# An alignment and FP4 feed-forward kernel: the wait for the edge codes moved from the fill to the scan, and the second tile's order changed

**Profile.** One profiled execution on the slowest core, in us unless ns is written; L12 is line 12 of the kernel. 1 busy time (PEld: TensorE's weight loads), 2 busy tenths in 40 slices (PEclk: granted clock), 3 DMA queues, 4 the chain that ended last, 5 costly groups with the idle time before them and its releaser, 6 DMA issues. The chain is left out here.

```text
span 775.5 us, 13739 instructions; the slowest of 8 cores (772.5 to 775.5 us)
## 1 busy us (share of the span) xinstructions
PE 578.2 (75%) x3402; PEld 332.7 (43%) x3402; DVE 689.1 (89%) x4102; ACT 369.3 (48%) x1198; POOL 92.1 (12%) x112
## 2 busy tenths in 40 slices
PE   3874777777777777756555756666698799999998
PEld 2433444444444444433333434343243345455555
DVE  5788999999999999999999998989668988998493
ACT  3573555555555556665554554554132323433243
POOL 3430000000000000000000000000053534412111
PEclk9995555555555555555555555555599999999999
DMA  8122111111111111130000000000200000000000
GB/s 257 55 68 56 23 38 25 36 26 37 25 36 25 37 25 37 25 111 11 15 25 14 16 13 27 11 2 1 68 28 0 14 27 2 27 15 14 14 15 28
DMA packets 55613, 25.78 MB, mean 33 GB/s; under 512 B 44660, under 2 KB 45428, under 8 KB 55536
## 3 DMA queue, kind: packets, MB, share of 16 engines
q1 hardware_dynamic: 55536, 24.90, 12.8%
HBM read 19.66 MB, written 5.23 MB: 32 GB/s over the span
## 5 line engine op out<-in xcount | busy, mean ns | idle before, releaser
L658 PE MATMUL edge<-f_R,shift_back 64*64 64x2 f32 x632 | 117.3, 253 | 82.8 <-DVE f_R L602 81.8
L658 PEld LDWEIGHTS edge<-f_R,shift_back 64*64 64x64 f32 x632 | 90.0, 202 | 148.7 <-DVE f_R L602 148.7
L706 ACT ACTIVATE f_u<-edge,big_edge 64x2 f32<-64x2 f32 x316 | 81.5, 258 | 131.2 <-PE edge L658 128.9
L917 DVE TENSOR_TENSOR_SCAN b_N<-codes,b_N 64x33 f16<-64x33 f16 x636 | 136.4, 214 | 3.3 <-ACT codes L991 0.5
L1845 PE MATMUL m_gu<-wgu,m_xT 128*128 128x512 f16 (+1 forms) x576 | 123.0, 370 | 8.3 <-DVE m_h L1725 4.7
L991 ACT ACTIVATE codes<-edge,last_edge 64x2 f16<-64x2 f32 x316 | 83.2, 263 | 96.2 <-PE edge L961 93.0
L961 PE MATMUL edge<-b_N,shift_on 64*64 64x2 f16 x316 | 65.9, 209 | 77.2 <-DVE b_N L917 72.5
L602 DVE TENSOR_TENSOR_SCAN f_R<-f_u,f_Dr 64x17 f32<-64x17 f32 x636 | 111.6, 176 | 1.5 <-issue 0.2
L594 DVE TENSOR_TENSOR f_u<-f_R 64x16 f32<-64x16 f32 x636 | 102.3, 161 | 1.5 <-PEq L167 0.9
L961 PEld LDWEIGHTS edge<-b_N,shift_on 64*64 64x64 f16 x316 | 39.4, 125 | 113.9 <-DVE b_N L917 111.8
L1845 PEld LDWEIGHTS m_gu<-wgu,m_xT 128*128 128x128 f16 x576 | 56.2, 100 | 67.8 <-DVE m_h L1725 5.7
(11 more groups left out here) (194 smaller groups left out, 1068.8 us busy)
## 6 DMA issues: line engine op xcount, KB each, us to landing
p_raw<-in_L_ffn_w_gate_dram SPq DMA_DIRECT2D x11, 256.0 KB, 2.8
p_raw<-in_L_ffn_w_up_dram SPq DMA_DIRECT2D x11, 256.0 KB, 2.7
f_Dr<-table SPq DMA_DIRECT2D x160, 16.0 KB, 1.8
d_xin<-in_x_dram SPq DMA_DIRECT2D x4, 512.0 KB, 8.0
table<-d_s SPq DMA_DIRECT2D x8, 256.0 KB, 2.0
p_raw<-in_L_ffn_w_down_dram SPq DMA_DIRECT2D x8, 256.0 KB, 2.6
m_craw<-in_ctx_dram SPq DMA_DIRECT2D x2, 1024.0 KB, 7.3
m_xin<-in_x_dram SPq DMA_DIRECT2D x8, 256.0 KB, 3.4
```

The source lines that it names most:

```text
L658: nc.tensor.matmul(edge[:, (s // 2) % 2, 0:2], c["shift_back"][:, :], R[:, r - 1:r + 1, CW], start=True, stop=True).then_inc(shifted, 1)
L706: nc.scalar.activation(u[:, at:at + 2, 0], edge[:, (s // 2) % 2, 0:2], ACT.Identity, bias=c["big_edge"][0:PD, 0:1]).then_inc(placed, 1)
L917: nc.vector.tensor_tensor_scan(N[:, rho, 0:1 + 2 * CW], codes.halves(SLOTS - 1 - done), N[:, (rho + 1) % BODY, 0:1 + 2 * CW], 1.0, ALU.is_ ...
```

**Starting point.**

| what | value |
|---|---|
| time, median of 3 runs | 777.83 us (776.9 to 777.91) |
| time of the profiled execution | 777.27 us |
| its span on the slowest core | 775.5 us (cores 772.5 to 775.5) |
| busy: VectorE, TensorE, ScalarE, GpSimd | 689.1, 578.2, 369.3, 92.1 us |
| granted TensorE clock, share of full speed, 340 to 560 us / 610 to 760 us | 0.50 / 0.99 |
| VectorE busy in 400 to 460 us | 56.36 of 60 us |
| TensorE busy in 610 to 760 us | 145.88 of 150 us |

**Task.**

```python
D = _pairwise_euclidean(small, large)          # ctx [512,512], layernorm(x) [512,512]
# R[i,j] = D[i,j] + min(R[i-1,j], R[i,j-1], R[i-1,j-1])
R = _dtw_cost(D)
i_idx, j_idx, valid = _backtrack(R, T_small, T_large)
expanded = jnp.zeros((T_large, d)).at[j_idx].add(small[i_idx] * valid[:, None])
...
def _L0_ffn_ref(x, w_gate, w_up, w_down):      # 512 -> 1408 -> 512
    gate = fp4_linear(x, w_gate)               # x and w quantised in blocks of 16
    y = fp4_linear(x, w_up)
    h = jax.nn.silu(gate) * y
    return fp4_linear(h, w_down)
x = x + _L0_xattn_ref(ctx_1024, _layernorm(x))
x = x + _L0_ffn_ref(_layernorm(x), L0_ffn_w_gate, L0_ffn_w_up, L0_ffn_w_down)
```

**Change tried.** On the way back, VectorE's wait for the edge codes of an even slot stands directly ahead of the scan and no longer ahead of that slot's counts and fill. In the feed-forward part, the third gate (g2) of tile 1 goes ahead of the normalisation and quantisation of tile 3's input; ScalarE copies the turned input of tile 2 before it writes the high part of the first hidden values, and no longer after; GpSimd splits the second context block at the end of tile 0 instead of in tile 1.

```diff
         for done in range(skipped, SLOTS):
             chunk, q = divmod(done, CH)
             rho = BODY - 1 - done % BODY
-            if done % 2 == 0:
-                dve.wait_ge(placed, done // 2)
             if q in count_rows(chunk):
                 counts(chunk - 1, COUNT_ROWS.index(q))
             fill.vector(dve, CHUNKS_ + chunk, 2 * q)
             if chunk >= EARLY_CHUNK and q not in COUNT_ROWS:
                 early.vector(dve, (chunk - EARLY_CHUNK) * (CH - 2) + q - (q > 1) - (q > 3) - 3, cnt, cnt_ready, cnt_out)
+            if done % 2 == 0:
+                dve.wait_ge(placed, done // 2)
             dve.wait_ge(row_done, done)
             nc.vector.tensor_tensor_scan(N[:, rho, 0:1 + 2 * CW], codes.halves(SLOTS - 1 - done),
...
-ORDERS[1] = "m h0 h1 h2 h3 h4 g0 h5 h6 g1 h7 E Z X0 X1 X2 X3 X4 g2 X5 X6 X7".split()
+ORDERS[1] = "m h0 h1 h2 h3 h4 g0 h5 h6 g1 h7 E g2 Z X0 X1 X2 X3 X4 X5 X6 X7".split()
...
                 box(3, 0, 3)
                 rstd_of(2)
                 split_ctx(0)
+                split_ctx(1)
                 return
             if inside(n, 1):
                 low(n + 1, qx, xhi, xlo)
-            if n == 1:
-                split_ctx(1)
             if inside(n, 3):
                 box(n + 3, (n + 3) // NT, (n + 3) % NT)
...
             silu(n, t, 1)
             if inside(n, -2):
                 ht_evac(act, n - 2, 1)
+            if n == 1:
+                xt_evac(2, 2)
             high(n - 1, qh, h_steps, h_turned, hhi)
             if inside(n, -2):
                 ht_evac(act, n - 2, 2)
             if inside(n, 2) and n > 1:
                 size_x(n + 2)
             if inside(n, 1):
-                xt_evac(n + 1, t + 1)
+                if n > 1:
+                    xt_evac(n + 1, t + 1)
             else:
                 size_chunk(0)
                 size_chunk(1)
```

**Outcome.** New time over old: 0.9947, so faster.

The kernel took 773.96 us (median) after the change against 777.66 us before; the ratio is 0.9947, with a 95% interval of 0.9937 to 0.9957. That is 0.5% faster, 3.7 us by the medians and 4.1 us by the ratio, where 14.5 us were forecast.

What follows compares the result with a forecast made beforehand. The prediction took the way back to be paced by the loop of edge codes through TensorE and ScalarE, with the fill in it. Terms: 777.8 - 12.5 (way back) - 2 (feed-forward part) = 763 us, range 753 to 773.

Steps and rivals of the forecast that it cites:

- The loop: Way back: edge codes go round and the fill waits for them before the even scan; removing the fill saves 12.5 us.
- two thirds: Way back: share taken of the 19 us (158 turns x 0.12 us) that would go if all were bound by codes.
- the way to the other side: Way back: VectorE's own pace binds, nothing saved, second wait before even scans costs 3 us, giving 781 us; slower 0.06.
- The rival of the prediction: The same as the way to the other side: way back bound by VectorE's own pace, 781 us; slower 0.06.
- The 2 us of the feed-forward part: Feed-forward part: earlier x copy and gate remove most of TensorE's waits of 2.19 and 1.61 us; 2 of 3.8 us counted.

**Why the kernel gained 4 us and not 14.5.**

**The loop was read rightly, as far as the runs show.** The prediction took the way back to be paced by a loop: an odd scan, a shift on TensorE, a copy of two edge codes on ScalarE, and then a weight step (the fill) that waited for the codes ahead of the even scan three slots later. Taking the fill out of that loop was to save 12.5 us. In one run the wait was moved to the scan, and the scan carried no other wait, as it read the row of the even slot before it; that kernel leaves the dependence of even rows on odd rows out. It took 762.01 us, ratio 0.9782, and the way back fell from 204.5 to 189.0 us. That is 15.5 us, of the size that was forecast. In the kernel before, the median scan of an even slot started 0.176 us after its codes landed; in that run 0.033 us. So the fill stood in the loop with 0.176 - 0.033 = 0.143 us, where 0.12 was taken, and in 75% of the even slots of the kernel before, where two thirds were taken, VectorE's first instruction started within 0.08 us of the codes.

**The step that failed is the price of the moved wait itself.** The sum charged nothing for it; only the way to the other side did, at 0.01 us per even scan, a tenth of a step of 0.09 us by estimate, and no row stands behind the tenth. The even scan already waited for the row before it. With the codes as its second wait, one of the two became an instruction of its own on VectorE's queue: the line of the wait for the row shows 318 such instructions after the change and 23 before. Each starts 0.117 us behind the fill and puts the scan another 0.065 us back, so that a typical pair of slots takes 0.321 + 0.260 = 0.58 us (the medians after the change) where two slots without the instruction would take 2 x 0.254 = 0.51 (the odd slots' median before). That is slower than the codes go round, which by estimate takes (0.784 + 0.033 + 0.260) / 2 = 0.54 us a pair. A round trip lands them 0.784 us after the odd scan's start, the scan that reads them is issued 0.321 + 0.260 + 0.321 = 0.902 us after it, and the difference, 0.118 us, is close to the median of 0.119 that the trace shows between codes and scan. So in most slots the codes no longer set the pace of the way back (10% of the even scans start within 0.08 us of them), and VectorE's own issue took their place. This is the main cause of the small gain: with the wait moved alone, one more such instruction in each odd slot made the way back 13.9 us longer (787.56 us in all), and taking the instruction away, in the run told above, 11.5 us shorter, 0.044 us apiece both ways. That the two are equal is in part chance, for without the instruction 74% of the even scans start within 0.08 us of their codes, so that the codes bind again. Measured by that run, the move saved 15.5 us and gave 11.4 of them back (200.4 - 189.0).

The Trainium skill, "Perfetto Trace Analysis", section "Identifying Dependency Chains", says that instructions waiting on several engines may get EventSemaphore instructions put ahead of them. The trace agrees: VectorE raises one of the two semaphores and ScalarE the other, and the count on that line goes from 23 to 318.

**The rival of the prediction was half right.** It said that VectorE's own pace binds, nothing is saved, and the second wait costs 3 us. VectorE's pace binds only after the change, not before it, and the second wait is what makes it bind: it cost 11.4 us, after 15.5 had been saved.

**The 2 us of the feed-forward part did not come.** The prediction saw TensorE wait 2.19 and 1.61 us for the second tile's x copy and for a gate product of the tile before, and counted about half. Both waits went, and the work behind them only ran earlier: with these changes alone the kernel took 778.11 us, ratio 0.9999. Before, TensorE also waited 1.96 us ahead of the alignment product of tile 4; after, it waits 6.09 us there, which is about the sum of the three (5.8 us). That product needs a mask from VectorE, and VectorE's chain was not shorter. The gate product used to run inside VectorE's wait for a ScalarE step and now runs inside its wait for GpSimd: from the start of tile 3's normalisation to the next block maximum of the hidden values it took 611.71 - 602.53 = 9.18 us before and 608.16 - 599.00 = 9.16 us after. The prediction named that chain as having hardly a gap, and should have counted nothing for a lead on an engine that VectorE feeds. This is a second term that missed, by 2 us of the 10 to 11.

**What stays open.** Where the fill waits for the codes, a wait instruction behind it cost only 0.008 us: 294 of them in the kernel before made the way back 2.4 us longer. That it is taken up while the fill is held was read from the start times and not tried by itself. How much of the 11.4 us is due to the dependence on the odd row, which went with the instruction, was not tried apart either; slot by slot the start times put it at 0.6 to 1.9 us, an estimate. And why 0.065 us behind the single scan come to 0.044 us on average was not shown.

**What to carry to other kernels.**

Before a wait is moved, look whether its new instruction already has one: here the second became an instruction of its own, and in a stream of steps of 0.12 to 0.14 us its 0.065 us is half a step. When a loop of waits is shortened, work out at what period the engine's own issue takes over (here 0.58 us a pair of slots with the wait instruction, 0.51 without) and stop counting there. A lead won on one engine was worth nothing here, as the chain of the engine that feeds it did not get shorter.

**What the runs showed of the hardware that was not expected.**

An instruction that only holds a wait, one already met, cost very different times by what stood before it: 0.008 us where the step before it mostly waited for the codes itself, 0.044 us on average where it did not. And where a scan counted its semaphore up by 2, its only wait came out as an instruction of its own, 318 times, with the scan 0.065 us behind it (median), while the scans beside it that counted by 1 carried theirs; that the count is the reason was not tried by itself.
